# First attention group, end of attention and output stores reordered in a cross-attention and quantised-FFN kernel

### What is the reference?

```python
x = x + cross_attention(layernorm(x), ctx, mask, Wq, Wkv, Wproj, bproj)  # 16 heads of 32, 154 keys, softmax with no padding
h = layernorm(x, g, b)
# _qlinear: amax = 99.5% quantile of |h|, h rounded to int8 steps of amax/127; w rounded to -1, 0, 1 times mean|w|
h = qlinear(h, w1)                 # 512 -> 2048
h = gelu(h)
out = x + qlinear(h, w2)           # 2048 -> 512, its own quantile over all of gelu(h)
```

### What does the change do?

There are five parts.

1. In group 0 ScalarE normalises group 1 between the fifth and the sixth weight sum, where it came after the second chunk of exponentials. The copy of wproj (`wp_h`) goes from before the sixth sum to after the copies of the values. VectorE computes the statistics for group 1 before it copies out the row maxima.
2. The x1 store of the last group is split into two halves with the last weight piece's store between them; VectorE waits for the second half only before it overwrites tiles 2 and 3.
3. VectorE loads the quantile's flag before it waits for the last matmul of the minimum, not after.
4. In the hidden stage group 0 is written out by itself: z tiles are copied out between the copies of the transposed h, and the rounding of group 1 comes after the third z tile; VectorE takes the integers of group 1 after its second z tile, not its first.
5. In the output stage ScalarE issues the 32 output stores, each before the copy of a tile three further on; SyncE issues loads only. ScalarE's loop there is written out.

```diff
@@ SyncE
-            store_x1(GROUPS - 1)
-            store_piece(GROUPS - 1)
+            for half, done in enumerate(("spill", "spill_last")):
+                at = slice(TILES - GT + 2 * half, TILES - GT + 2 * half + 2)
+                sp.wait_ge(S["dve_x1"], at.stop)
+                sp.dma_start(x1_dram[:, at, :], xs[:, at, :]).then_inc(S[done], 16)
+                if half == 0:
+                    store_piece(GROUPS - 1)
...
             sp.wait_ge(S["spill"], 16 * GROUPS)
+            sp.wait_ge(S["spill_last"], 16)
...
-                if u >= 2:
-                    sp.wait_ge(S["dve_out"], u - 1)
-                    sp.dma_start(out_v[:, tile_of(u - 2), :], x1g[:, (u - 2) % OCT, :])\
-                        .then_inc(st_out[(u - 2) % OCT], 16)
-            for u in range(TILES - 2, TILES):
-                sp.wait_ge(S["dve_out"], u + 1)
-                sp.dma_start(out_v[:, tile_of(u), :], x1g[:, u % OCT, :]).then_inc(st_out[u % OCT], 16)
@@ ScalarE
                 exp_chunk(g, 1)
-                if first:
-                    act.wait_ge(S["dve_ln"], 2)
-                    normalise(1, first=True)
                 reciprocal(g, 0, first)
...
             abs_sums(0, 5)
+            act.wait_ge(S["dve_ln"], 2)
+            normalise(1, first=True)
+            abs_sums(5, 7)
+            for b in range(BATCH):
+                act.wait_ge(S["pe_v"], b + 2)
+                nc.scalar.copy(vmain[:, b, :], bank[V_MAIN[b]]).then_inc(S["act_v"], 1)
+                if b == 0:
+                    abs_sums(7, 8)
             act.wait_ge(S["ld_wp"], 16)
             nc.scalar.activation(wp_h, wp_raw, ACT.Copy, scale=WSCALE).then_inc(S["act_wp"], 1)
-            abs_sums(5, 6)
-            for b in range(BATCH):
-                abs_sums(6 + b, 7 + b)
-                act.wait_ge(S["pe_v"], b + 2)
-                nc.scalar.copy(vmain[:, b, :], bank[V_MAIN[b]]).then_inc(S["act_v"], 1)
...
             h_round(xs[:, 3, :])
+            evacuate_z(0, 0, stay=False, first=True)
             evacuate_hT_tile(2)
+            evacuate_z(0, 1, stay=False, first=True)
             evacuate_hT_tile(3)
-            for g in range(GROUPS):
-                z_turn(g, first=g == 0, stay=g >= KEPT0, last=g == GROUPS - 1)
+            evacuate_z(0, 2, stay=False, first=True)
+            h_round(xs[:, GT:2 * GT, :])
+            for j in range(3, Z_JOBS):
+                if j == 6:
+                    evacuate_hT(1)
+                evacuate_z(0, j, stay=False, first=True)
+            for g in range(1, GROUPS):
+                z_turn(g, stay=g >= KEPT0, last=g == GROUPS - 1)
...
+            def store_out(u):
+                act.wait_ge(S["dve_out"], u + 1)
+                act.dma_start(out_v[:, (u + KEPT0 * GT) % TILES, :], x1g[:, u % OCT, :]).then_inc(st_out[u % OCT], 16)
...
+                if k >= 3:
+                    store_out(k - 3)
                 evacuate_q2T(0, k)
-            with act.Fori(1, TILES // OCT - 1) as o:
+            for o in range(1, TILES // OCT):
                 for k in range(OCT):
                     if k + 2 < OCT:
                         gelu_loaded(o, k + 2)
-                    else:
+                    elif o + 1 < TILES // OCT:
                         gelu_loaded(o + 1, k + 2 - OCT)
+                    store_out(OCT * o + k - 3)
                     evacuate_q2T(o, k)
...
+            for u in range(TILES - 3, TILES):
+                store_out(u)
@@ VectorE
-                maxima_out(g, first)
                 if first:
                     ch.wait()
                     ln_first(ch, GT, GT, GT).then_inc(S["dve_ln"], 1)
+                maxima_out(g, first)
+                if first:
                     split_k(1)
...
+            dve.wait_ge(S["spill_last"], 16)
             ch.link(centre(2))
...
+            full = dve.value_load(flag_i[0:1, 0:1], min_val=0, max_val=1)
             dve.wait_ge(S["pe_min"], 2)
             scale_of(ch, bank[6][:, P:P + 1])
-            full = dve.value_load(flag_i[0:1, 0:1], min_val=0, max_val=1)
...
-                    if j == 0 and not last:
+                    if j == (1 if first else 0) and not last:
                         h_integers(g + GT, xs[:, bass.ds(GT * (g + 1), GT), :], q1)
...
-            with dve.Fori(0, KEPT0) as g:
+            z_turn(0, first=True)
+            with dve.Fori(1, KEPT0) as g:
                 z_turn(g)
```

More of the change, by code:

```diff
@@ L310, in build @@
         bank_h = [b.bitcast(fp16) for b in bank]
-        names = """ld_const ld_bc ld_ctx ld_piece ld_wq ld_wp ld_mask st_piece ld_wt spill
+        names = """ld_const ld_bc ld_ctx ld_piece ld_wq ld_wp ld_mask st_piece ld_wt spill spill_last
         pool_zero pe_ctxT dve_ctxT pe_kT dve_kT pe_v dve_v act_v act_sum pe_gam dve_gam dve_half pool_mid
@@ L906, in evacuate_z, with z_turn @@
                 nc.scalar.copy(kept(g, j) if stay else zslot[j], z_bank(j)).then_inc(S["act_g"], 1)
-            def z_turn(g, stay=False, first=False, last=False):
+            def z_turn(g, stay=False, last=False):
                 if not last:
@@ L920, in z_turn @@
                         z_guess_sign(2 * (g - 3) + 1)
-                    evacuate_z(g, j, stay, first)
+                    evacuate_z(g, j, stay, first=False)
                     if j == 4 and g == 1:
@@ L1539, in z_eights, with z_turn @@
                 last.then_inc(S["dve_cand"], 1)
-            def z_turn(g, stay=False, last=False):
+            def z_turn(g, stay=False, first=False, last=False):
                 for j in range(Z_JOBS):
                     z_eights(g, j, stay)
-                    if j == 0 and not last:
+                    if j == (1 if first else 0) and not last:
                         h_integers(g + GT, xs[:, bass.ds(GT * (g + 1), GT), :], q1)
```

### What does the profiler show before the change?

One profiled execution on the slowest core, in us unless ns is written; L12 is line 12 of the kernel. 1 busy time (PEld: TensorE's weight loads), 2 busy tenths in 40 slices (PEclk: granted clock), 3 DMA queues, 4 the chain that ended last, 5 costly groups with the idle time before them and its releaser, 6 DMA issues.

```text
span 875.8 us, 14258 instructions
## 1 busy us (share of the span) xinstructions
PE 764.4 (87%) x4552; PEld 352.6 (40%) x4598; DVE 728.8 (83%) x1735; ACT 518.0 (59%) x702; POOL 289.9 (33%) x250
## 2 busy tenths in 40 slices
PE   5988799999999999999999975059999916999998
PEld 4542253352443533523524422024444403555554
DVE  7673968889889889888898698849999988888885
ACT  3457264446544733654454265148889777988883
POOL 0734156367185364572853591000011100000000
PEclk9997999999999999999999998569999967999999
DMA  9997514506425235145162302718676106399992
GB/s 273 375 327 238 124 46 129 143 23 184 105 92 138 61 110 143 39 152 130 59 174 66 122 1 84 145 44 327 258 308 256 45 1 252 118 342 350 368 366 78
DMA packets 127884, 144.43 MB, mean 165 GB/s; under 512 B 72493, under 2 KB 99501, under 8 KB 122721
## 3 DMA queue, kind: packets, MB, share of 16 engines
q1 hardware_dynamic: 123136, 128.82, 46.7%
q10 hardware_dynamic: 4705, 15.07, 4.6%
HBM read 65.39 MB, written 54.79 MB: 137 GB/s over the span
## 4 chain that ended last, share of the span: by engine, by line
PE 53%; DVE 25%; issue 7%; DMA 6%; ACT 4%; POOL 2%; SPq 1%; DVEq 0%; ACTq 0%; POOLq 0%
PE quad L2083 12%; DVE mid L1538 10%; PE quad L1836 8%; PE quad L1714 8%; DVE m_max L1187 5%; PE quad L2062 3%; PE quad L1810 3%; PE quad L1802 3%; PE quad L1805 3%; PE quad L1814 3%; PE quad L1790 3%; DMA stage<-in_wproj 2%; PE quad L1780 2%; DMA mask_spill<-mask_b 2%; PE quad L1746 2%
## 5 line engine op out<-in xcount | busy, mean ns | idle before, releaser
L765 ACT ACTIVATE wmix<-quad 128x512 f32<-128x512 f32 x160 | 81.7, 607 | 128.1 <-PE quad L1790 128.1
L1987 PE MATMUL quad<-wmix,stage 128*128 128x512 bf16 x498 | 112.3, 382 | 3.0 <-ACT qst L906 1.8
L2083 PE MATMUL quad<-wmix,piece 128*128 128x512 bf16 x496 | 113.3, 381 | 0.8
L1714 PE MATMUL quad<-wmix,stage 128*128 128x512 f16 x384 | 88.6, 385 | 4.0 <-POOL stage L587 2.7
L1187 DVE TENSOR_REDUCE m_max<-quad 128x8 f32<-128x1240 f32 x64 | 89.5, 1447 | 0.1
L587 POOL TENSOR_TENSOR stage<-late,stage 128x512 f16<-128x512 f32 x32 | 45.7, 1428 | 128.2 <-DVE stage L1210 128.2
L1836 PE MATMUL quad<-stage,wmix 128*128 128x512 f16 x336 | 76.6, 386 | 3.6 <-DMA stage<-xn_spill 3.6
L1987 PEld LDWEIGHTS quad<-wmix,stage 128*128 128x128 bf16 (+1 forms) x512 | 49.2, 99 | 60.1 <-ACT qst L906 2.3
L2083 PEld LDWEIGHTS quad<-wmix,piece 128*128 128x128 bf16 x512 | 49.1, 98 | 53.6 <-issue 1.4
L1028 ACT COPY piece<-quad 128x2048 bf16<-128x2048 bf16 x31 | 57.7, 1860 | 12.3 <-PE quad L2062 12.1
L1714 PEld LDWEIGHTS quad<-wmix,stage 128*128 128x128 f16 x384 | 36.6, 99 | 49.0 <-issue 5.2
(11 more groups left out here) (292 smaller groups left out, 1550.1 us busy)
## 6 DMA issues: line engine op xcount, KB each, us to landing
stage<-z_spill SPq DMA_DIRECT2D x24, 1024.0 KB, 7.9
z_spill<-qst SPq DMA_DIRECT2D x24, 512.0 KB, 2.9
z_spill<-piece SPq DMA_DIRECT2D x18, 512.0 KB, 2.6
xs<-in_w ACTq DMA_DIRECT2D x8, 1024.0 KB, 10.6
piece<-in_w SPq DMA_DIRECT2D x16, 512.0 KB, 5.4
x_spill<-xs SPq DMA_DIRECT2D x8, 1024.0 KB, 3.9
qst<-x_spill SPq DMA_DIRECT2D x32, 256.0 KB, 7.7
out<-qst SPq DMA_DIRECT2D x32, 256.0 KB, 7.4
```

The costliest lines, as they stand in the source:

```text
L765: nc.scalar.activation(PT[:, c % 2, i, :], bank[i], ACT.Exp, scale=SCALE)\
L1714: last = mm(bank[P_BANK[t]], ao[:, c, t * P:(t + 1) * P], w[:, c, :], start=c == n == 0, stop=c == CC - 1 and n == 2)
L1987: last = mm(dst[:, n * GW:(n + 1) * GW], hqT[:, k, bass.ds(P * t, P)], w1T[:, k, j * P:(j + per_bank) * P], start=k == 0, stop=k == CC - 1)
L2083: last = mm(bank[4 + k % 4], q2T[:, k % 2, j, :], w2T[:, j, :], start=j == 0, stop=j == JT - 1)
```

### How fast was the old version?

| what | value |
|---|---|
| median of 3 runs | 880.85 us (879.74 to 886.8) |
| profiled execution, its own time | 877.61 us |
| span in its profile | 875.8 us |
| busy share PE, DVE, ACT, POOL | 87%, 83%, 59%, 33% |
| mean granted TensorE clock | 0.949 |
| group 0's scores begin (L1780 after the copy L864) | 65.04 us |
| q projections for group 1 begin; the first pair, and a later pair | 98.54 us; 7.04 us, 5.29 us |
| statistics of the last x1 tile end (L1213) | 539.77 us |
| first MAX8 of the hidden stage | 589.76 us |
| output stage, one tile: matmuls begin (L2083) | every 4.35 us |
| its copy of the transposes (L1028), mean | 1.86 us |
| last final sum begins (L1654) | 872.56 us |

### What did the forecast say?

The prediction saw different waits bounding the kernel in turn, with TensorE setting the output stage at 4.35 us per tile. 8 + 3.4 + 0.5 + 1.6 - 0.5 = 13 us off 880.85, about 868 us, 8 times in 10 between 860 and 878.

### Did it help?

| | before | after |
|---|---|---|
| median | 880.41 us (876.71 to 893.62, 16 runs) | 868.84 us (867.72 to 880.02, 16 runs) |
| profiled execution, its own time | 877.61 us | 868.57 us |
| span in its profile | 875.8 us | 866.8 us |

A forecast was written before the change was run, and what follows sets the result against it.

The forecast's parts named there:

- The spill: End of attention: VectorE's wait until the x1 store lands, 4.01 us after 539.07, shrinks by 3.4 us.
- The flag: After attention: the flag's load, 0.8 us, slips behind a 0.6 us wait, gaining 0.5 us.
- The first hidden group: Hidden stage: first MAX8 can start 4.7 us earlier, but VectorE then waits for group 1's rounding; 1.6 us won.
- Group 0: Before group 1's q projection: the normalised activations' store goes 7.9 us earlier; 7 plus 1 us counted, 8 in all.
- the sharing: Group 0: x loads still in flight at 72 us stretch the store, so 7 us counted of 7.9.
- The second: Group 0, q projection for group 1: TensorE arrives about 4 us sooner and waits less at a lowered clock, 1 us.
- The reason inside group 0: Normalising (5.75 us) fits ScalarE's 8.30 us idle before the wproj copy; then only SyncE's list, until 72.52, holds the store.
- The output stage: Output stage: a store issue costs ScalarE about 0.42 us of 0.48 free per tile; 0.5 us lost.
- The way to a slower kernel: Output stores cost ScalarE 0.78 us, 4.65 a tile, losing 10 or more; early store brings 2: 884 us; slower over 1%: 0.07.

### Why the time came out near the forecast, though the largest term was nearly twice too large

The forecast took 13 us off 880.85 and said 868 us. The medians are 880.41 and 868.84 us; the ratio 0.9885 (0.9848 to 0.9921) is worth 10.1 us, and the leads read from the two profiles add up to 9.05. The number fits better than the sum behind it: 9.05 off 880.41 would be 871.4 us, and that the median came out 2.5 us below this is luck.

**The main cause** is that two engines wait less for a transfer. TensorE begins the q projection for group 1 4.8 us earlier (93.78 against 98.54), because the normalised group 1 is stored and loaded back earlier; VectorE no longer stands 3.40 us for the last x1 store. Reordering group 0 alone took the kernel from 880.55 to 876.8 us (ratio 0.9956, 0.9916 to 0.9997); the split spill, the earlier flag and the first hidden group together, without the rest, gave 0.9934 (0.9899 to 0.9968), of which the spill is 3.4 us; the stores on ScalarE alone gave 0.9996 (0.9956 to 1.0036). The three multiply to 0.9886.

**The spill** was forecast at 3.4 us, as VectorE's wait for the landing. Right: the lead over the kernel before grew from 4.46 to 7.82 us over it.

**The flag** was forecast at 0.5 us, the load hidden behind a 0.6 us wait; it gave 0.9. **The first hidden group** was forecast at 1.6 us, because VectorE would start its search 4.7 us earlier and then wait for the rounding of group 1. It gave 1.5: the search began 4.4 us earlier relative to the first rounding, and VectorE waited 2.29 us for that rounding.

**Group 0 is the step that failed.** It was forecast at 8 us: the store of the normalised group 1 would go 7.9 us earlier, 7 of which would be left after sharing with the x loads, and 1 more would come from TensorE waiting less at a lowered clock. It gave 4.4 to 4.8. The store did go 7.6 us earlier (72.88 against 80.45), but the q projection that needs it began only 4.8 us earlier, and its first 24 matmuls took 7.35 us where they had taken 7.04. Two terms were wrong. The first is the sharing, counted at 0.9 us: it cost 2.8, as from first issue to landing the store took 9.1 us instead of 6.3. With 1.5 MB of the x loads left out it took 6.6, and the kernel 863.87 us in one run. The second had the wrong sign, because TensorE was counted 4 us sooner at the projection and was free 6.7 us sooner (88.23 against 94.97), more than its data gained. So it idled longer (5.55 us, before 3.57), and the granted clock, 1.00 until 87 us, was 0.79 over 87 to 94 and 0.61 over 94 to 99: in part at 1.2 GHz instead of 2.4. With fewer loads it idled 1.16 us and the same matmuls took 5.35 us. The length of the idle time alone does not set this price: with only the wproj copy moved, TensorE idled 3.38 us and they took 8.22. The Trainium skill, page "DMA: Bandwidth & Descriptors", section "Issuing engines are not separate DMA queues", says that transfers of all issuing engines run on the same 16 DMA engines and interleave; by that, ScalarE's x loads and SyncE's store had to share, and the trace agrees, with a DMA share of 1.10 over 73 to 80 us.

**The reason inside group 0** was half right. The forecast called the 8.30 us for which ScalarE stood before the wproj copy free room for the normalising. It is room, and no more: with that copy alone moved away, and the normalising late, no gain was measured (ratio 1.0024, 0.9975 to 1.0073), as the scores then waited for the stacked q, which landed at 65.0 us. It also held that SyncE's own list sets the store's time. Putting the store ahead of the keys in that list brought nothing that the runs show (0.9929, 0.9882 to 0.9976, against 0.9885 for the change): two issues then took 11.51 us, and the store landed at 84.25 us instead of 81.97, in an execution whose start-up transfers were slower already. Twelve issues of the keys took 17.3 us before the loads were over and 7.7 us after, so the list was slow while the DMA engines were full.

**The output stage** was forecast to lose 0.5 us, each store costing ScalarE 0.42 us of the 0.48 it has free per tile. The stores cost nothing that shows: the 0.34 us of an issue run beside the gelu. The way to a slower kernel, 0.78 us per issue with ScalarE as the limit, did not come; with the stores alone moved the stage took 133.45 us, before 133.36. Nothing was won from SyncE either, as TensorE sets 4.35 us per tile.

**Not forecast:** 1.0 us lost at the start of that stage. TensorE's granted clock was 0.50 in the first matmuls of both kernels. Before, it was 0.78 over the stretch from 6 to 8 us after SyncE's first z load; after, it was still 0.50 in that stretch. The loss comes with the split spill, the flag and the first hidden group, in eight profiles of eight kernels: in the four with these three edits the first eight matmuls took 3.62 us, and the stage from its first transposes to the last final sum 144.2 to 144.5 us; in the four without them 2.92 to 3.16 and 143.4 to 143.6. Which of the three does it, and by what way, stays open. The Trainium skill, page "TensorE: Matmul & The Clock Gate", section "Part 1: The HAM clock gate (the "warmup" mystery)", says that the moment of the rise varies from run to run of the same kernel. No kernel was profiled twice here, so no run shows that; the eight profiles fall into the two groups above without overlap.

### What carries over to other kernels?

Where a transfer is to go earlier, read the DMA share of the stretch it moves into, not only the idle time of the engine that feeds it: in a full stretch the lead at issue (7.6 us here) is not the lead at landing (4.7), and an engine that gains more than its data waits longer and may start at the lower clock. Add up leads between the same events of both traces; that shows in one table which of several edits paid (here 3.4 us from a split store, none from moving 32 issues). Compare the profiles of all variants before a small loss is put down to chance: the 1.0 us at the output stage's start stood in every kernel with the same three edits. A stall of an engine that is not on the chain is worth only what is put into it.

### What was not expected of the hardware?

- An issue of a transfer on ScalarE overlaps the activation ahead of it: 0.34 us at 781.47 us, in the same moment as a gelu of 2.00 us. In group 0, where the issue waits for the activation's result, it came after it (46.47 us, behind a sum that ends at 46.44).
- The time that SyncE needs to issue goes with how busy the DMA engines are: twelve issues of 38.5 KB took 17.3 us under full load and 7.7 us without, and two issues of 512 KB took 0.94, 1.69 and 11.51 us.
- The same start-up code can take 10.95 or 19.85 us for its eight issues of the stacked q, and all that follows shifts: the q projection began at 98.54 us in one profile and at 105.96 and 105.97 in two others with the same group 0.
